# Mamba-2 block with FFN: the old state's decay read from a table in DRAM in place of being summed and exponentiated in every chunk

### What is the reference?

```python
def _mamba2(hidden_states, ...):          # 1024 tokens x 512, 128 heads of 64, state 128, 8 groups, chunks of 128
    proj = hidden_states @ in_proj_w.T
    gate, hBC, dt = split(proj)           # 8192, 8192 + 2*8*128, 128
    hBC = silu(causal_conv4(hBC) + conv_b)
    hs, Bx, Cx = split(hBC)
    dt = softplus(dt + dt_bias)
    X = hs * dt
    A_cs = cumsum(-exp(A_log) * dt)                       # inside each chunk of 128 tokens
    Y_diag = ((Cc @ Bc.T) * exp(segsum(A_dt))) @ X        # inside a chunk
    states = (Bc * exp(A_cs[..., -1:] - A_cs)).T @ X      # what a chunk adds to the state
    new_states = carry(states, exp(A_last))               # from chunk to chunk
    Y_off = (Cc @ prev_states) * exp(A_cs)                # the old state's output: the change is here
    y = Y_diag + Y_off + D * hs
    xg = y * silu(gate)
    xr = xg * rsqrt(mean(xg * xg over 1024 channels) + 1e-5)
    return (xr * norm_weight) @ out_proj_w.T
x = x + layernorm(mamba2(layernorm(x)))
x = x + layernorm((silu(u @ W_gate.T) * (u @ W_up.T)) @ W_down.T)     # u = layernorm(x), 1376 wide
```

### What does the change do?

The prologue takes the exponential of the cumulated sums once, for all heads, and stores it as a float32 table in DRAM with 32 stores. In the scan SyncE loads the rows of chunk c + 2 with two loads, each spread over 64 partitions. The third sum on TensorE, its exponential on ScalarE and their semaphores are gone; VectorE waits for the load instead.

```diff
@@ prologue, SyncE, between two groups of the B and C projections
+                sp.wait_ge(s_ecs, 1)
+                for J in range(G):
+                    for r in range(2):
+                        for q in range(2):
+                            h = 16 * J + 8 * r + 4 * q
+                            sp.dma_start(ecs_dram[J, q, :, r, :, :].rearrange("c i t -> i c t"), ecs[h:h + UP, :, :])\
+                              .then_inc(s_ecst, 16)
                 group(G - 2, 1, True)
@@ prologue, ScalarE
                     act.wait_ge(s_cum, 3)
+                    act.activation(ecs[:, :, :], banks(2, 2).rearrange("p (c t) -> p c t", c=NC), ACT.Exp)\
+                       .then_inc(s_ecs, 1)
                     act.activation(part[0][:, :], banks(2, 2), ACT.Copy).then_inc(s_parta, 1)
@@ heads, SyncE
+                def load_ecs(J, q, c):
+
+                    wait(sp, s_t1, done7(J, q, max(c - 2, 0)))
+                    for r in range(2):
+                        sp.dma_start(edec[c % 2][r * HD:(r + 1) * HD, :],
+                                     ecs_dram[J, q, c, r].partition_broadcast(HD)).then_inc(s_ecs[c % 2], 16)
...
                     load_bcg(J, q, 1)
+                    load_ecs(J, q, 1)
+                    load_ecs(J, q, 2)
                     for n in range(first + UP, first + UT + 3):
                         load_w(J, n)
                     for c in range(NC - 2):
                         load_bcg(J, q, c + 2)
+                        if c:
+                            load_ecs(J, q, c + 2)
@@ heads, ScalarE, exp_sums
-                    if c:
-                        wait(act, s_t1, done7(J, q, max(c - 2, 0)))
-                        act.wait_ge(s_e, done7(J, q, c))
-                        act.activation(edec[c % 2][:, :], EB, ACT.Exp).then_inc(s_eexp, 1)
@@ heads, VectorE
                             dve.wait_ge(s_yo, done7(J, q, c))
-                            dve.wait_ge(s_eexp, done7(J, q, c))
+                            loads = 4 * (2 * J + q) + c // 2 + 1 if c % 2 else 3 * (2 * J + q) + c // 2
+                            dve.wait_ge(s_ecs[c % 2], 32 * loads)
                             wait(dve, s_y2, done7(J, q, c - 1))
                             dve.tensor_tensor(y_off[:, :], YO, edec[c % 2][:, :], ALU.mult).then_inc(s_t1, 1)
@@ heads, TensorE
-                def sum_starts(J, q, c):
-
-                    wait(pe, s_eexp, done7(J, q, c - 1))
-                    pe.matmul(EB, half_st[:, :], sums_mv[:, :, tok(c)], start=True, stop=True).then_inc(s_e, 1)
...
                             sum_decays(J, q, c + 1)
-                            sum_starts(J, q, c + 1)
                         pe.wait_ge(s_m, done8(J, q, c) + 1)
```

More of the change, by code:

```diff
@@ L85, in build @@
         lnd_dram = nc.dram_tensor("lnd_scratch", (3, G, 2, 2, UP, L), BF16, kind="Internal").ap()
+        ecs_dram = nc.dram_tensor("ecs_scratch", (G, 2, NC, 2, UP, P), F32, kind="Internal").ap()
         dts_dram = nc.dram_tensor("dts_scratch", (G, P, 2, NC, 16), F32, kind="Internal").ap()
@@ L113, in build @@
         sums_st = sb("sums_st", [KS, 2, L], BF16)
-        half_st = sb("half_st", [KS, P], BF16)
-        rows_f = sb("rows_f", [KS, 8], F32)
+        rows_f = sb("rows_f", [KS, 6], F32)
         cpar = sb("cpar", [P, 2 * UP, TAPS + 2], F32)
@@ L294, in prologue @@
     xT_hi, xT_lo, acc, ident, tri, ones = (a[n] for n in ("xT_hi", "xT_lo", "acc", "ident", "tri", "ones"))
-    dts_dram, lnd_dram, w_main = a["dts_dram"], a["lnd_dram"], a["w_main"]
+    dts_dram, lnd_dram, ecs_dram, w_main = a["dts_dram"], a["lnd_dram"], a["ecs_dram"], a["w_main"]
     w_hi, w_lo, w_raw, hb, mv, rstd, eps_t, x_sb, stats = (
         a[n] for n in ("w_hi", "w_lo", "w_raw", "hb", "mv", "rstd", "eps_t", "rows_sb", "stats"))
-    sums_mv, sums_st, half_st, rows_f = (a[n] for n in ("sums_mv", "sums_st", "half_st", "rows_f"))
+    sums_mv, sums_st, rows_f = (a[n] for n in ("sums_mv", "sums_st", "rows_f"))
     ctx = ExitStack()
@@ L324, in prologue @@
         rest = sb("prest", [HEADS, L], F32)
+        ecs = sb("pecs", [HEADS, NC, P], F32)
         most = sb("pmost", [HEADS, 1], F32)
@@ L348, in prologue @@
         s_scaled, s_lnd, s_lrest, s_lst = sem("scaled"), sem("lnd"), sem("lrest"), sem("lst")
+        s_ecs, s_ecst = sem("ecs"), sem("ecst")
         s_part, s_parta, s_keep = sem("part"), sem("parta"), sem("keep")
@@ L431, in _ @@
                 sp.wait_ge(s_lst, 16 * 3)
+                sp.wait_ge(s_ecst, 16 * 4 * G)
                 sp.wait_ge(s_lnb, 1)
@@ L443, in _ @@
                     .then_inc(s_pat, 1)
-                pool.tensor_copy(half_st[:, :].rearrange("k (r d) -> k r d", r=2),
-                                 rows_f[:, 6:8].unsqueeze(2).to_broadcast([KS, 2, HD])).then_inc(s_pat, 1)
                 pool.wait_ge(s_act, 4)
@@ L677, in cumulate @@
                 def cumulate():
+                    dve.wait_ge(s_ecs, 1)
                     dve.wait_ge(s_parta, 1)
@@ L868, in heads @@
     bcg_dram, acs_dram, lnd_dram, dts_dram = a["bcg_dram"], a["acs_dram"], a["lnd_dram"], a["dts_dram"]
-    sums_mv, sums_st, half_st, cpar = (a[n] for n in ("sums_mv", "sums_st", "half_st", "cpar"))
+    ecs_dram = a["ecs_dram"].rearrange("J q c r i t -> J q c r (i t)")
+    sums_mv, sums_st, cpar = (a[n] for n in ("sums_mv", "sums_st", "cpar"))
     x, hst, between = a["x"], a["rows_sb"], Between(a)
@@ L904, in heads @@
         s_silu, s_skip, s_tr, s_tev = sem("silu"), sem("skip"), sem("tr"), sem("tev")
-        s_d, s_dabs, s_dexp, s_e, s_eexp, s_m = (sem(n) for n in ("d", "dabs", "dexp", "e", "eexp", "m"))
+        s_ecs = [sem(f"ecs{s}") for s in range(2)]
+        s_d, s_dabs, s_dexp, s_m = (sem(n) for n in ("d", "dabs", "dexp", "m"))
         s_xdec, s_carry, s_state = sem("xdec"), sem("carry"), sem("state")
@@ L918, in heads @@
         GATE = [banks(4), banks(5)]
-        D, EB, YD, YO, ST = banks(2, 2), banks(6), banks(7), banks(0), banks(1)
+        D, YD, YO, ST = banks(2, 2), banks(7), banks(0), banks(1)
         EARLY = (0, 1, 2)
@@ L970, in load_bcg @@
                       .then_inc(s_bcg[c % 2], 16)
+                def load_ecs(J, q, c):
[3 more added lines that the diff above has]
+                                     ecs_dram[J, q, c, r].partition_broadcast(HD)).then_inc(s_ecs[c % 2], 16)
                 def unit(J, q):
                     first = UT * q
-                    sp.wait_ge(a["s_pat"], 3)
+                    sp.wait_ge(a["s_pat"], 2)
                     wait(sp, s_yd, done8(J, q, 0))
@@ L1405, in hs_tile @@
                         pe.wait_ge(s_y1, done8(J, q, 0))
-                        pe.wait_ge(s_eexp, done7(J, q, 0))
                     pe.wait_ge(s_lo, JW * J + n + 1)
@@ L1478, in norm_group @@
                     pe.wait_ge(s_gev, done8(J, 1, NC))
-                    pe.wait_ge(s_eexp, done7(J, 1, NC - 1))
                     for k in range(2 * G):
@@ L1728 @@
     k = np.arange(P)
-    rows = np.zeros((KS, 8), np.float32)
+    rows = np.zeros((KS, 6), np.float32)
     for part in range(3):
@@ L1736 @@
                 rows[row, 4 + r] = 1.0
-                rows[row, 6 + r] = 1.0
     arrays = {
```

### Where does the old version spend its time?

One profiled execution on the slowest core, in us unless ns is written; L12 is line 12 of the kernel. 1 busy time (PEld: TensorE's weight loads), 2 busy tenths in 40 slices (PEclk: granted clock), 3 DMA queues, 4 the chain that ended last, 5 costly groups with the idle time before them and its releaser, 6 DMA issues. The chain is left out here.

```text
span 1992.3 us, 30528 instructions
## 1 busy us (share of the span) xinstructions
PE 1908.6 (96%) x10946; PEld 1539.9 (77%) x10946; DVE 1394.7 (70%) x1646; ACT 1144.0 (57%) x1461; POOL 513.9 (26%) x374
## 2 busy tenths in 40 slices
PE   6899999999999999999999999999999999968997
PEld 5687877887788778877887788778877887757886
DVE  7766687668866786778677867785778577873236
ACT  4544586457645764576467646764676467632233
POOL 1341350135013511351135113511351035200001
PEclk9999999999999999999999999999999999989999
DMA  2364333333333333333333333333333333411122
GB/s 92 101 187 152 114 123 100 98 113 121 99 102 112 114 106 102 112 111 109 101 112 109 112 102 112 109 111 102 112 109 106 102 116 107 151 53 37 48 69 90
DMA packets 102698, 210.90 MB, mean 106 GB/s; under 512 B 14848, under 2 KB 41088, under 8 KB 102592
## 3 DMA queue, kind: packets, MB, share of 16 engines
q1 hardware_dynamic: 100208, 205.37, 32.0%
q0 software_dynamic: 2384, 3.94, 0.6%
HBM read 191.97 MB, written 17.30 MB: 105 GB/s over the span
## 5 line engine op out<-in xcount | busy, mean ns | idle before, releaser
L60 PE MATMUL psum<-xT_hi,w_hi 128*128 128x512 f32 x1336 | 542.7, 406 | 20.2 <-DVE w_lo L1035 10.6
L62 PE MATMUL psum<-xT_hi,w_lo 128*128 128x512 f32 x1336 | 523.4, 392 | 0.0
L61 PE MATMUL psum<-xT_lo,w_hi 128*128 128x512 f32 x1336 | 522.6, 391 | 0.0
L1340 POOL TENSOR_TENSOR hsc<-hb,cpar 128x1024 f32<-128x1024 f32 x64 | 137.3, 2145 | 889.0 <-ACT hb L1128 889.0
L1223 DVE SCALAR_TENSOR_TENSOR hb<-psum,cpar,hb 128x1023 f32<-128x1023 f32 x189 | 242.3, 1282 | 130.7 <-ACT hb L1109 126.2
L60 PEld LDWEIGHTS psum<-xT_hi,w_hi 128*128 128x128 f32 x1336 | 251.7, 188 | 93.6 <-issue 22.9
L62 PEld LDWEIGHTS psum<-xT_hi,w_lo 128*128 128x128 f32 x1336 | 251.6, 188 | 55.0
L61 PEld LDWEIGHTS psum<-xT_lo,w_hi 128*128 128x128 f32 x1336 | 252.1, 189 | 47.6
L1194 DVE TENSOR_TENSOR m_t<-m_t,bcg 128x1024 f32<-128x1024 f32 x128 | 184.1, 1438 | 85.0 <-ACT m_t L1063 84.8
L68 PE MATMUL psum<-w_hi,g_hi 128*128 128x512 f32 x512 | 206.1, 403 | 3.0 <-DVE g_lo L1275 2.6
L70 PE MATMUL psum<-w_hi,g_lo 128*128 128x512 f32 x512 | 202.9, 396 | 0.0
(11 more groups left out here) (154 smaller groups left out, 3060.9 us busy)
## 6 DMA issues: line engine op xcount, KB each, us to landing
bcg<-bcg_scratch SPq DMA_DIRECT2D x128, 768.0 KB, 4.3
w_raw<-w_main SPq DMA_DIRECT2D x256, 256.0 KB, 2.6
w_raw<-w_ffn SPq DMA_DIRECT2D x22, 256.0 KB, 2.6
w_raw<-w_down SPq DMA_DIRECT2D x22, 256.0 KB, 2.5
w_raw<-w_bcdt SPq DMA_DIRECT2D x17, 256.0 KB, 3.1
bcg_scratch<-hb SPq DMA_DIRECT2D x8, 512.0 KB, 3.5
bcg_scratch<-pb_st SPq DMA_DIRECT2D x8, 512.0 KB, 3.4
bcg_scratch<-pg_st SPq DMA_DIRECT2D x8, 512.0 KB, 4.6
```

What stands on the lines that cost most here:

```text
L60: pe.matmul(out, w_hi[:, w], x_hi[:, kc, cols], start=(kc == 0), stop=False)
L61: pe.matmul(out, w_hi[:, w], x_lo[:, kc, cols], start=False, stop=False)
L62: last = pe.matmul(out, w_lo[:, w], x_hi[:, kc, cols], start=False, stop=(kc == KC - 1))
L1340: pool.tensor_tensor(hsc[:, 4 * q + i, :], hb[i % 2][:, :], cpar[:, 4 * q + i, TAPS + 1:TAPS + 2].to_broadcast([P, L]), ALU.mult).then_inc ...
```

### What were the times without the change?

| | before |
|---|---|
| median of 3 runs | 1994.24 us (1993.87 to 1995.03) |
| the profiled execution's own time | 1994.17 us |
| its span in the profile | 1992.3 us |
| TensorE busy | 1908.6 us (96%), 10946 matmuls |
| VectorE busy | 1394.7 us (70%) |
| ScalarE busy | 1144.0 us (57%) |
| GpSimd busy | 513.9 us (26%) |
| mean granted TensorE clock | 0.993 of full speed |
| DMA | 210.90 MB, 106 GB/s in the mean |

### Did it help?

Run time stayed within half a per cent, down by 0.29%.

| | before | after |
|---|---|---|
| median | 1994.24 us (9 runs, 1993.87 to 1995.03) | 1988.41 us (9 runs, 1986.51 to 1990.49) |
| the profiled execution's own time | 1994.17 us | 1986.51 us |
| its span | 1992.3 us | 1984.7 us |
| TensorE busy | 1908.6 us | 1889.2 us |
| ScalarE busy | 1144.0 us | 1090.5 us |

The ratio is 0.9971, with a 95% interval of 0.9962 to 0.998: the kernel became 5.8 us faster, where 16 us had been forecast. The profiled execution is the fastest of the nine, so the profile shows 7.6 us of span gained, 1.8 us more than the medians do.

A forecast was written before the change was run, and what follows sets the result against it. TensorE, busy for 96% of the span, was taken to set the pace of the scans. The terms -24 + 6 + 2 = -16 us gave 1978 us, between 1964 and 1989, with chance 0.83 of faster by over 0.2%.

The forecast's parts named there:

- Each sum is worth 0.215 us, not the 0.31 us to the next start: Scans, TensorE: each of 112 third sums holds it 0.31 us; 0.215 goes, 0.1 stays; 24 us saved.
- A part comes back in the two short chunks of a unit: Scans, two short chunks per unit, which no gate half follows: about 0.2 us lost waiting each time, 6 us.
- The prologue was put at 2 us: Prologue: one added 128x1024 exponential, 1.1 us, and 32 stores in SyncE's order; 2 us put on the path.
- The loads would come late: Scans: new loads or table loads behind them late, 0.3 us per chunk, 34 us more, 2012 us; chance slower 0.08.

### Why was the prediction right in its direction and wrong in its size?

**The main cause of the outcome.** The kernel got faster because 112 sums left TensorE, which sets the pace of the scans: with the change in the scans alone it took 1981.36 us against 1994.35, 13.0 us less. It got only 5.8 us faster because forming and storing the table in the prologue costs about half of that: with the table alone, formed and read by nobody, the kernel took 1999.66 us against 1993.32, 6.3 us more. The largest part that a run sets apart is the 32 small stores standing in one block in SyncE's order: spread over the places where SyncE otherwise waits, they brought the ratio to the kernel before from 0.9971 to 0.9948, 4.6 us, of which the traces place 2.6 at the stores.

**Each sum is worth 0.215 us, not the 0.31 us to the next start: right.** From one chunk's own output to the next, the steps without other limits got 0.17 to 0.27 us shorter, mostly 0.21. The remaining 0.1 us, the change to the matmuls of the chunk's own output, YD, stayed. This kept the forecast from promising 35 us instead of 24. The Trainium skill, "TensorE: Matmul & The Clock Gate", section "Wait — 56ns, not 53.3ns?", gives 215.7 ns from start to start for 512 columns at the higher clock; the trace before agrees, with 0.43 us for two.

**A part comes back in the two short chunks of a unit: right.** It was forecast that the way over absolute value, exponential and VectorE's product would take 6 us back (32 x 0.2). The steps into these chunks won at most 0.02 us instead of 0.21, and the matmuls that need the product start 0.05 us behind its end: 32 x 0.2 = 6 us.

**What the forecast left out: a second chain in the second units.** In 8 of the 16 units (the second of each group of heads) the matmuls of the old state's output, YO, wait 0.70 us for the state in chunk 3, and that chunk's step got 0.42 us longer, 3.4 us in all. The forecast put nothing on this. What sets it is GpSimd: two additions of squares, of 2.54 and 3.34 us, stand ahead of its carried state of chunk 1, from which VectorE forms the state for chunk 2. The carried state began at 888.54 us before and at 888.59 after, though TensorE was 0.2 to 0.4 us earlier; VectorE follows in order, and its state for chunk 3 began at 894.52 before and 894.53 after. In the kernel after:

```profile
885.29 3.34 POOL L1352 TENSOR_TENSOR sq_acc<-sq_acc,gate 128x1024 f32<-128x1024 f32 x1
...
888.59 1.51 POOL L1372 TENSOR_TENSOR carried<-state,dts 128x512 f32<-128x512 f32 x1
...
890.13 0.69 DVE L1267 TENSOR_TENSOR state<-carried,psum 128x512 f32<-128x512 f32 x1 [0.35 <-POOL carried L1372]
...
894.53 0.68 DVE L1267 TENSOR_TENSOR state<-carried,psum 128x512 f32<-128x512 f32 x1
...
895.31 1.13 PE L1463 MATMUL psum<-bcg,state 128*128 128x128 f32 x8 [0.70 <-DVE state L1267]
```

and in the kernel before:

```profile
888.54 1.51 POOL L1351 TENSOR_TENSOR carried<-state,dts 128x512 f32<-128x512 f32 x1
...
894.52 0.68 DVE L1246 TENSOR_TENSOR state<-carried,psum 128x512 f32<-128x512 f32 x1
...
895.30 1.13 PE L1448 MATMUL psum<-bcg,state 128*128 128x128 f32 x8
```

In the trace before, YO started at 895.30, directly behind YD, and the state had been ready at 895.20. There was 0.1 us to spare; in the first units, from which the forecast was read, the state was ready 0.78 us ahead (817.95 and 818.73). With the second of these additions cut to one column of 1024 the step was 0.13 us shorter than before instead of 0.42 longer. Put off to chunk 3 instead, it held up VectorE's product there, and the kernel took 1998.74 us.

**The prologue was put at 2 us: this is the step that failed.** It measured 6.3 us by itself. The exponential is about as large as the 1.1 us forecast: TensorE's wait behind it rose from 1.59 to 2.58 us. The stores were waved through as a part of 2 us without multiplying: 32 stores of 0.38 us hold SyncE for 12.29 us, and the weight load behind them went out at 157.35 us where it had gone out at 141.70. ScalarE and VectorE could split these weights into their halves only then, and TensorE waited 3.01 us; some of it replaced later waits, and about 2.6 us stayed. The two waits make 3.6 us; where the rest of the 6.3 went is not shown. The first unit has the same mechanism in small, on the side of the loads: its first four table loads stand in SyncE's order ahead of a weight load, and TensorE waited 0.52 us there in the changed kernel and 1.27 us with the change in the scans alone.

**The loads would come late: did not happen in the scans.** That was the forecast's way to a slower kernel. The loads take longer than a weight tile with the bytes of two of them, 4.6 us against 2.7, and the chunk's other table lands 0.6 us later, but all of it a chunk ahead; TensorE waited for that other table 0.4 us in all between 300 and 1800 us, VectorE shows no wait for the new rows, and the kernel with rows of the weights loaded in the table's place won its 13 us.

**What stays open.** By the traces the sums on TensorE gave -24 us, the short chunks took back 6, the chain in the second units 3.4, and the first scan started 6.2 us later: -24 + 6 + 3.4 + 6.2 = -8.4 us. The profiled execution won 7.6; the medians differ by 5.8. Of the 6.2 us 2.85 are two stretches at the lower clock level, and one of them, 1.45 us, also stands in the trace with the change in the scans alone, whose prologue is that of before; so the traces charge the prologue's table with less than the 6.3 us that the medians do. The executions of the changed kernel spread over 4 us (1986.51 to 1990.49), with a granted clock of 0.988 to 0.991 against 0.993 in the trace before; those of before spread over 1.2 us beside them, but over 3.5 on the chip of the first experiments (1991.36 to 1994.83). Stretches at the lower clock level stand behind TensorE's waits in the prologue, not in the same places in every trace: the same 16 matmuls behind the same wait of 2.58 us took 3.42 us in one kernel and 2.02 in the one with the table alone. How much of the 1.8 us between the profiled execution and the medians they are was not measured.

### What carries over to other kernels?

Work that is moved out of a loop is paid where it lands: count the issue time of every small transfer in the queue that also feeds the busiest engine, and put them behind the loads and into the places where that queue waits. When the pacing engine is made faster, look for the chain with the least time to spare in every kind of iteration, not in one; half of the units here had 0.1 us where the others had 0.78. An elementwise job on GpSimd isn't free to move: beside VectorE's work on two SBUF operands it can stop that work, 2.82 us in place of 1.23 here.

### What did the hardware show that was not expected?

- GpSimd's addition and VectorE's product do not share, one waits for the other. With the addition put off to chunk 3, at 900.27 to 902.61 us, the product begun at 900.88 ended at 903.70, 1.09 us after the addition's end, against 1.23 us for the whole product undisturbed; all eight second units show the same. It goes the other way too: in the changed kernel the addition begun at 885.29 us while a product ran from 884.72 to 886.42 took 3.34 us, where it took 2.34 when it came first. The Trainium skill, "SBUF — State Buffer", section "SBUF: two separate sides", states that the port pair which the two share is "an exclusive lock, not a bandwidth split", held for the whole instruction, also against a VectorE instruction with two SBUF inputs; the trace agrees with these numbers.
- A load that spreads one row of 2 KB over 64 partitions lands in 4.6 us in the median, beside 2.7 us for a weight tile of twice its bytes; it is issued behind the chunk's other table, and how much of it is queueing was not measured.
- The clock's low stretches differ from run to run of nearly the same instructions: 3.42 and 2.02 us for the same 16 matmuls. The Trainium skill, "TensorE: Matmul & The Clock Gate", section "What's actually happening", calls the number of matmuls at the lower clock when a kernel starts run-variable for one and the same kernel. The traces agree as far as they go: of the same first twelve matmuls of 128x512, nine took 0.46 us or more in the kernel before and in the changed one, four with the table alone, whose program is the same up to there.
